# A graph layer's second walk: logits of two batches at a time, merges one batch later, five places for sums

### What does this kernel compute?

```python
# 6250 nodes, D = 256, second _gat_conv: heads = 1, out_ch = 256
h = (x @ W2).reshape(n, 1, 256)
a_src = jnp.sum(h * att_src[None], axis=-1)
a_dst = jnp.sum(h * att_dst[None], axis=-1)
e = jax.nn.leaky_relu(a_src[src] + a_dst[dst], 0.2)
m = jax.lax.stop_gradient(jax.ops.segment_max(e, dst, num_segments=n))
p = jnp.exp(e - m[dst])
denom = jax.ops.segment_sum(p, dst, num_segments=n)
alpha = p / denom[dst]
out = jax.ops.segment_sum(h[src] * alpha[..., None], dst, num_segments=n)
```

### What does the change do?

Logits are made for two batches (a unit) in every second step: TensorE spreads both batches into one bank (7), VectorE's five operations and ScalarE's exponential take 8 columns instead of 4. The bank that this sets free (6) becomes a fifth place for sums. `SW` has three buffers instead of two, `ST` four instead of three. Step n now merges batch n-1 instead of the last part of n-1 and the first of n; the second half of those merges stands between two of the logits' operations. TensorE waits for a semaphore of its own (`taken`) before it writes the spread bank again. The diff, cut to its core:

```diff
@@ -1137,27 +1137,31 @@
     RING = 6
     CHUNK = 3
     PAIRS = MIX["context"][1] + 1
-    SUMS = (0, 2, 4, 5)
-    assert SLOTS % B == 0
+    SUMS = (0, 2, 4, 5, 6)
+    SPREAD_AT = 7
+    SWS = 3
+    HOTS = 4
+    UNITS = NB // 2
+    assert SLOTS % B == 0 and NB % 2 == 0 and RING % 2 == 0
     with ExitStack() as st:
         sb, sem = allocator(st)
         place = carver(rings)
         G = place("w1_G", [P, RING, B, ROW2])
-        SW = place("w1_SW", [P, 2, B, P])
+        SW = place("w1_SW", [P, SWS, B, P])
         DR = sb("w1_DR", [P, 2, CHUNK, B * P], BF16)
         HS = place("w1_HS", [P, 2, ROW2])
-        ST = sb("w1_ST", [P, 3, B, P], BF16)
+        ST = sb("w1_ST", [P, HOTS, B, P], BF16)
         q = place("w1_q", [P, 2, QK])
         parts = sb("w1_parts", [P, TILES, 3, 2], BF16)
-        node = sb("w1_node", [P, 2, B, 2])
+        node = sb("w1_node", [P, 2, 2 * B, 2])
         rest = sb("w1_rest", [P, TILES, 2])
-        Z = sb("w1_Z", [P, 2, B, 1])
+        Z = sb("w1_Z", [P, 2, 2 * B, 1])
         PW = sb("w1_PW", [P, RING, B, 1])
...
@@ -1320,9 +1324,10 @@
 
         @block.scalar
         def _(act):
-            def weigh(n, r):
-                act.wait_ge(z_ready, n + 1)
-                act.activation(PW[:, r, :, :], Z[:, r % 2, :, :], ACT.Exp).then_inc(weighed, 1)
+            def weigh(u):
+                r = 2 * u % RING
+                act.wait_ge(z_ready, u + 1)
+                act.activation(PW[:, r:r + 2, :, :].rearrange("p r b h -> p (r b) h"), Z[:, u % 2, :, :], ACT.Exp).then_inc(weighed, 1)
 
             def keys(a):
                 def normal(t):
@@ -1444,37 +1449,36 @@
                     act.activation(xidx[:, :], SRC[:, bass.ds(s, 1)], ACT.Copy).then_inc(xstaged, 1)
             act.wait_ge(xz_ready, 1)
             act.activation(SELF[:, :, :], XZ[:, :, :], ACT.Exp).then_inc(self_ready, 1)
-            weigh(0, 0)
-            weigh(1, 1)
-
-            def step(n, r):
-                weigh(n + 2, (r + 2) % RING)
+            weigh(0)
+
+            def step(n):
+                if n % 2 == 0 and n // 2 + 1 < UNITS:
+                    weigh(n // 2 + 1)
 
...
         @block.tensor
         def _(pe):
-            def spread_nodes(b_, t=None):
-                n, r = b_.n, b_.slot(RING)
-                t = tiles_of(pe, b_) if t is None else t
-                pe.wait_ge(st_ready, n + 1)
-                if not isinstance(n, int) or n > 1:
-                    pe.wait_ge(z_ready, n - 1)
-                for (_, j, slots), at in zip(steps_of(b_), t):
-                    for b in slots:
-                        last = pe.matmul(PS[:, 6 + r % 2, b * 6:(b + 1) * 6], ST[:, r % 3, b, :],
-                                         parts[:, bass.ds(at, 1), :, :].rearrange("p a i b -> p (a i b)"), start=True, stop=True)
+            def spread_nodes(u):
+                for n in (2 * u, 2 * u + 1):
+                    t = tiles_of(pe, n)
+                    pe.wait_ge(st_ready, n + 1)
+                    if u > 0 and n == 2 * u:
+                        pe.wait_ge(taken, u)
+                    for (_, j, slots), at in zip(steps_of(n), t):
+                        for b in slots:
+                            c = (n % 2 * B + b) * 6
+                            last = pe.matmul(PS[:, SPREAD_AT, c:c + 6], ST[:, n % HOTS, b, :],
+                                             parts[:, bass.ds(at, 1), :, :].rearrange("p a i b -> p (a i b)"), start=True, stop=True)
                 last.then_inc(spread, 1)
 
             def sum_up(n, r, at, k, _, slots):
@@ -1482,17 +1486,17 @@
                 if not isinstance(n, int) or k > len(SUMS) - 1:
                     pe.wait_ge(merged, k + 2 - len(SUMS))
                 for b in slots:
-                    last = pe.matmul(PS[:, SUMS[at], 0:W], SW[:, r % 2, b, :], G[:, r, b, 1:1 + W], start=b == slots[0], stop=b == slots[-1])
+                    last = pe.matmul(PS[:, SUMS[at], 0:W], SW[:, n % SWS, b, :], G[:, r, b, 1:1 + W], start=b == slots[0], stop=b == slots[-1])
                 last.then_inc(summed, 1)
 
             def step(b, mixing=None, a=None):
                 n, r = b.n, b.slot(RING)
-                t, mine = tiles_of(pe, b.back(-3)) if b.among(NB - 3) else None, steps_of(b)
+                mine = steps_of(b)
                 seats = seats_of(b, len(SUMS))
                 for at, step_ in list(zip(seats, mine))[:len(mine) // 2]:
                     sum_up(n, r, at, *step_)
-                if b.among(NB - 3):
-                    spread_nodes(b.back(-3), t)
+                if n % 2 == 1 and (n + 3) // 2 < UNITS:
+                    spread_nodes((n + 3) // 2)
                 if mixing == "keys":
                     if a.fixed and a.base == 3:
                         pe.wait_ge(prepared, 2)
@@ -1621,8 +1625,8 @@
                     pe.matmul(PS[:, 0, 0:P], ones[:, :], diag[:, :], start=True, stop=False)
                     pe.matmul(PS[:, 0, 0:P], off[:, :], ident[:, :], start=False, stop=True).then_inc(spread_out, 1)
             pe.wait_ge(parts_ready, 1)
-            for n in range(3):
-                spread_nodes(At(None, RING, n))
+            spread_nodes(0)
+            spread_nodes(1)
             step(At(None, RING, 0))
             for b, mixing, a, phase in schedule(pe, 1, NB - 3):
                 step(b, mixing, a)
@@ -1631,8 +1635,7 @@
                 elif mixing == "queries":
                     queries(a, phase)
             for n in range(NB - 3, NB):
-                for at, step_ in zip(seats_of(n, len(SUMS)), steps_of(n)):
-                    sum_up(n, n % RING, at, *step_)
+                step(At(None, RING, n))
 
         @block.vector
         def _(dve):
@@ -1641,35 +1644,37 @@
             def turned_hot(b_):
                 u, v = divmod(b_.slot(2 * CHUNK), CHUNK)
                 dve.wait_ge(row_in[u], b_.round(2 * CHUNK) * 16 + 16)
-                if not b_.fixed or b_.base > 2:
-                    dve.wait_ge(spread, b_.n - 2)
-                dve.tensor_scalar(ST[:, b_.slot(3), :, :].rearrange("p b e -> p (b e)"), DR[:, u, v, :], lanes[:, 0:1], None, ALU.is_equal).then_inc(st_ready, 1)
-
-            def logits(n, r, rounds, between=lambda b: None):
-
-                dve.wait_ge(spread, n + 1)
-                dve.wait_ge(fetched[r], rounds * (16 * B) + 16 * B)
-                z = Z[:, r % 2, :, :]
-                dve.tensor_reduce(node[:, r % 2, :, :], PS[:, 6 + r % 2, 0:B * 6].rearrange("p (b i c) -> p b c i", b=B, i=3), X, ALU.add).then_inc(own, 1)
+                if b_.base >= HOTS:
+                    dve.wait_ge(spread, (b_.base - HOTS) // 2 + 1)
+                dve.tensor_scalar(ST[:, b_.base % HOTS, :, :].rearrange("p b e -> p (b e)"), DR[:, u, v, :], lanes[:, 0:1], None, ALU.is_equal).then_inc(st_ready, 1)
+
+            def logits(u, between=lambda c: None):
+
+                r = 2 * u % RING
+                dve.wait_ge(spread, u + 1)
+                dve.tensor_reduce(node[:, u % 2, :, :], PS[:, SPREAD_AT, 0:2 * B * 6].rearrange("p (b i c) -> p b c i", b=2 * B, i=3), X, ALU.add).then_inc(taken, 1)
+                dve.wait_ge(fetched[r], 2 * u // RING * (16 * B) + 16 * B)
+                dve.wait_ge(fetched[r + 1], 2 * u // RING * (16 * B) + 16 * B)
                 between(0)
-                dve.wait_ge(own, 4 * n + 1)
-                dve.tensor_tensor(z, G[:, r, :, 0:1], node[:, r % 2, :, 0:1], ALU.add).then_inc(own, 1)
+                z = Z[:, u % 2, :, :]
+                dve.wait_ge(taken, u + 1)
+                dve.tensor_tensor(z, G[:, r:r + 2, :, 0:1].rearrange("p r b h -> p (r b) h"), node[:, u % 2, :, 0:1], ALU.add).then_inc(own, 1)
                 between(1)
-                dve.wait_ge(own, 4 * n + 2)
+                dve.wait_ge(own, 3 * u + 1)
                 dve.scalar_tensor_tensor(z, z, SLOPE, z, ALU.mult, ALU.max).then_inc(own, 1)
                 between(2)
-                dve.wait_ge(own, 4 * n + 3)
-                dve.tensor_tensor(z, z, node[:, r % 2, :, 1:2], ALU.subtract).then_inc(own, 1)
-                dve.wait_ge(own, 4 * n + 4)
+                dve.wait_ge(own, 3 * u + 2)
+                dve.tensor_tensor(z, z, node[:, u % 2, :, 1:2], ALU.subtract).then_inc(own, 1)
+                between(3)
+                dve.wait_ge(own, 3 * u + 3)
 
                 dve.tensor_scalar(z, z, 1.0, None, ALU.min).then_inc(z_ready, 1)
-                between(3)
-
-            def scale(n, r, j):
-                dve.wait_ge(weighed, n + 1)
+
+            def scale(n, j):
+                dve.wait_ge(weighed, n // 2 + 1)
                 for b in (2 * j, 2 * j + 1):
-                    last = dve.tensor_scalar(SW[:, r % 2, b, :], iota_row[:, :], DST[:, bass.ds(n * B + b, 1)],
-                                             PW[:, r, b, :], ALU.is_equal, ALU.mult)
+                    last = dve.tensor_scalar(SW[:, n % SWS, b, :], iota_row[:, :], DST[:, bass.ds(n * B + b, 1)],
```

(107 more changed lines are left out.)

### What did one profiled run look like?

One profiled execution on the slowest core, in us unless ns is written; L12 is line 12 of the kernel. 1 busy time (PEld: TensorE's weight loads), 2 busy tenths in 40 slices (PEclk: granted clock), 3 DMA queues, 4 the chain that ended last, 5 costly groups with the idle time before them and its releaser, 6 DMA issues. The chain is left out here.

```text
span 3089.2 us, 46302 instructions
## 1 busy us (share of the span) xinstructions
PE 2430.0 (79%) x11245; PEld 1830.1 (59%) x11245; DVE 2348.7 (76%) x7089; ACT 1141.7 (37%) x4204; POOL 1818.3 (59%) x1892
## 2 busy tenths in 40 slices
PE   7768887888788778895777676677777775999998
PEld 6556666666566666683666454555555455667666
DVE  6799999999999999875777566677787776345345
ACT  5464444444444444341222111333333113343332
POOL 0267777777777777106777777777777745112111
PEclk9889999999999999997889887888888765999999
DMA  6478888888778788215666856544444444211310
GB/s 205 156 206 236 243 238 236 238 238 237 237 236 239 236 234 239 81 57 154 186 184 171 228 149 191 157 133 131 131 131 131 131 119 148 81 60 62 99 58 13
DMA packets 230864, 512.62 MB, mean 166 GB/s; under 512 B 49248, under 2 KB 116043, under 8 KB 230610
## 3 DMA queue, kind: packets, MB, share of 16 engines
q0 software_dynamic: 118128, 361.70, 41.2%
q1 hardware_dynamic: 97958, 134.64, 14.0%
q10 hardware_dynamic: 14524, 13.40, 1.3%
HBM read 463.94 MB, written 49.57 MB: 166 GB/s over the span
## 5 line engine op out<-in xcount | busy, mean ns | idle before, releaser
L1306 POOL DMA_INDIRECT weights<-table,SRC x880 | 844.4, 959 | 401.9 <-issue 260.5
L808 POOL DMA_INDIRECT w_G<-table,SRC x880 | 849.2, 965 | 327.5 <-issue 254.1
L910 PE MATMUL PS<-w_G,w_S 128*128 128x260 f32 x3520 | 855.2, 394 | 61.5 <-DVE ACC L986 60.9
L910 PEld LDWEIGHTS PS<-w_G,w_S 128*128 128x128 f32 x3520 | 654.2, 193 | 177.8 <-issue 73.6
L1485 PE MATMUL PS<-weights 128*128 128x257 f32 x1760 | 563.4, 463 | 52.1 <-issue 19.9
L1485 PEld LDWEIGHTS PS<-weights 128*128 128x128 f32 x1760 | 375.0, 231 | 141.1 <-issue 49.5
L841 ACT ACTIVATE w_G<-w_G 128x64 f32<-128x64 f32 x1760 | 444.3, 335 | 7.1
L979 DVE TENSOR_TENSOR w_G<-w_G,PS 128x512 f32<-128x512 f32 x660 | 431.7, 682 | 1.2 <-DVE ACC L992 0.6
L1325 ACT ACTIVATE w_PW<-w_Z 128x4 f32<-128x4 f32 x220 | 45.2, 205 | 824.1 <-DVE w_Z L1665 824.1
L986 DVE TENSOR_TENSOR ACC<-ACC,PS 128x520 f32 x464 | 318.6, 687 | 5.3 <-PE PS L910 1.4
L2431 POOL DMA_INDIRECT out<-Oe,who x64 | 70.9, 1108 | 397.1 <-DVEq L2476 366.0
(11 more groups left out here) (323 smaller groups left out, 3395.1 us busy)
## 6 DMA issues: line engine op xcount, KB each, us to landing
w_DR<-rows SPq DMA_DIRECT2D x146, 384.0 KB, 4.7
weights<-in_L_ffn_w SPq DMA_DIRECT2D x16, 1024.0 KB, 7.7
w_G<-table,SRC POOLq DMA_INDIRECT x880, 3.8
weights<-table,SRC POOLq DMA_INDIRECT x880
table<-ACC SPq DMA_DIRECT2D x49, 260.0 KB, 2.0
xbuf<-XR SPq DMA_DIRECT2D x8, 1040.0 KB, 10.2
XR<-xbuf SPq DMA_DIRECT2D x7, 1040.0 KB, 5.7
table<-row ACTq DMA_DIRECT2D x49, 129.0 KB, 2.2
```

Source lines behind the costliest of these rows:

```text
L808: pool.indirect_dma_start(G[:, r, b, :], None, table, IndexOn(ap=SRC[:, n * B + b:n * B + b + 1], axis=0)).then_inc(fetched[r], 16)
L910: last = pe.matmul(PS[:, 2 * at + a, 0:W // layer.banks], lhsT, rhs, start=b == slots[0], stop=b == slots[-1])
L1306: pool.indirect_dma_start(G[:, r, b, :], None, table, IndexOn(ap=SRC[:, n * B + b:n * B + b + 1], axis=0)).then_inc(fetched[r], 16)
```

### How fast was the old version?

| | before |
|---|---|
| median of 3 runs | 3088.39 us (3086.18 to 3088.93) |
| profiled execution, its own time | 3091.03 us |
| its span | 3089.2 us |
| TensorE / VectorE / ScalarE / GpSimd busy | 2430.0 / 2348.7 / 1141.7 / 1818.3 us |
| mean granted TensorE clock | 0.906 |

### What was expected?

The prediction took GpSimd's gathers to bound the second walk, where the change acts. It summed 3088.4 us + 2 for the walk's end - 0.5 for slightly fewer collisions with GpSimd = 3090 us, range 3085 to 3094.5.

### What happened to the run time?

Run time stayed within half a per cent, up by 0.20%.

| | before | after |
|---|---|---|
| median of 25 runs | 3087.41 us (3084.82 to 3091.61) | 3093.68 us (3089.37 to 3097.36) |
| ratio, 95% interval | | 1.0020 (1.0013 to 1.0026) |
| profiled execution, its own time | 3091.03 us | 3095.89 us |
| its span | 3089.2 us | 3094.2 us |
| TensorE / VectorE / ScalarE / GpSimd busy | 2430.0 / 2348.7 / 1141.7 / 1818.3 us | 2424.3 / 2248.8 / 1124.3 / 1819.7 us |

A forecast was written before the change was run, and what follows sets the result against it.

The forecast's parts named there:

- within 0.2%: Whole kernel: the case that the time stays within 0.2% of before, given a chance of 0.79.
- 2 us for the end of the walk: After the second walk's last gather: the last landing releases two batches, whose scales and merges add about 2 us.
- 0.5 us for fewer collisions: Second walk: slightly fewer collisions of VectorE's operations with GpSimd, taking 0.5 us off the time.
- slower by over 0.2%: Whole kernel: the case of a time over 0.2% longer, chance 0.11; its way was a ring stalling where mixing work is thick.
- GpSimd's gathers bound the walk: Second walk, about 1401 to 2523 us: GpSimd's gather sets the pace, 1.26 us each, and all 880 gathers stay.
- its ring of six batches would not stall: Second walk: sums and merges come later, but the six-deep ring leaves room for a batch or more, so GpSimd never stalls.
- 0.43 us a batch saved on VectorE: Second walk: halving five small operations saves about 0.43 us a batch, mostly becoming longer waiting, already 0.64 us a batch.
- two more pairs of scales: After the last landing in the second walk: two further pairs of scales follow, about 1.2 us.
- two or three more merges: After the last landing in the second walk: two or three further merges follow, 0.42 us each.
- strongest way to the other side: Second walk: halving the small VectorE operations takes 8 ns from each of 880 gathers, 7 us, giving 3083 us; no chance of its own.

### Why was the prediction right or wrong?

The prediction was 3090 us with a range of 3085 to 3094.5 us, most likely within 0.2% of before. The measured 3093.68 us lies in the range, near its upper end. That is in part luck. The prediction reckoned with 1.5 us more than before (2 us for the end of the walk, less 0.5 us for fewer collisions) and the change cost 6.3 us; the kernel before came out at 3087.41 us in 25 runs, 1.0 us under the three runs from which the prediction started. And 6.3 us are 0.203%, with an interval of 0.13 to 0.26%: on the line between "within 0.2%" (0.79) and "slower by over 0.2%" (0.11).

Main cause: the merges that come a batch later. With them put back to their old places, and the pairs, the shared bank, the five places and the buffers kept, the kernel took 0.2 us more than the kernel before (interval -2.2 to 3.4), where the whole change took 6.3 us more (4.0 to 8.0). The traces of the changed kernel and of the one with the merges put back differ by 3.5 us in the cost of the walk's 880 gathers, and by 1.5 us in the tail, the stretch from VectorE's first operation behind the last landing to the next stage. The converse, later merges alone in the kernel before, was not run.

- That GpSimd's gathers bound the walk, that its ring of six batches would not stall, and that 0.43 us a batch saved on VectorE would only lengthen its wait: right. VectorE was busy 100 us less, its wait for landings between 2000 and 2470 us grew from 59.4 to 93.1 us, and no gap between gathers passed 0.32 us.
- That the tail costs about 2 us: the mechanism was right, the size was off. It was 3.4 us. The prediction took two more pairs of scales (1.2 us) and two or three more merges at 0.42 us each. There were four more merges. One stands between the logits' operations and put 0.8 us ahead of the first sum; the three behind it, with the scales between them, took 2.6 us, for merges follow one another at 0.83 to 0.93 us and not at 0.42. Making only the last two batches of the kernel before wait together lengthened its tail by 2.9 us and its median by 2.9 us (interval -0.6 to 4.9); taking the last pair apart in the changed kernel shortened the tail by 2.2 us.
- That there would be 0.5 us fewer collisions with GpSimd: this is the step that failed. The walk's gathers cost 2.6 us more. The surplus (what gathers took beyond the undisturbed 0.945 us) did fall at the five small operations of the logits, from 1.1 to 0.1 us, but rose by 3.7 us at all others. The prediction counted how many small operations there are and took the rest as unchanged; what matters is which longer operations run at the moment a gather begins, and the new order of the merges changed that. Its strongest way to the other side, 7 us won because there are half as many small operations, failed with the same reasoning: they had 1.1 of the 10.2 us of surplus before, and no more to give back.

That VectorE's work lengthens gathers is shown: with three of its operations per tile cut from 256 columns to one, in a stretch in which VectorE waits, the cost of the 880 gathers fell by 3.7 us and the median came to 2.4 us over the kernel before in place of 6.3. That the order of the merges decides how often is supported by every trace: the four kernels with later merges and whole operations have a surplus of 12.5 to 14.0 us, the three with the old order 9.3 to 11.2 us. Why this order meets more gathers stays open. The guess that it is what stands directly behind a landing fell: with the one-hot moved ahead of the wait the surplus was 12.5 us, and with the merges moved behind the logits and the last pair taken apart too it was 14.0 us. Each kernel has one trace, so a difference of 1 us in the surplus says nothing.

The first and the last gather of the two profiled runs are only 1.6 us further apart after than before, not 2.6, for the memset at the walk's start held one gather for 4.02 us in the one and 2.78 us in the other. It began 0.25 us behind the start of the second gather in both; why it held the fourth gather in the one and the fifth in the other is open.

### What carries over to other kernels?

Where GpSimd's indirect DMAs set the pace, VectorE is not free even while it waits: look at the mean of one gather over hundreds, not only at its waits, and ask which VectorE operations on SBUF alone are running when a gather begins. Batching that halved cheap operations off the path won nothing here, and what is batched at the end of a loop comes due after the last landing; take the last batch apart, and cost the tail by the distance from one operation to the next, not by its busy time. When a change has several parts, put one back before tuning around the rest.

### What did the runs show of the hardware that was not expected?

In the eight traces a gather that began 0.15 us or more into one of VectorE's one-hots or 256- or 257-column operations on SBUF alone (0.3 to 0.5 us each) waited for the end of that operation, in 244 of 244 cases: it took up to 1.21 us in place of 0.945 us. Over the walk this costs 9 to 14 us of some 1110. The surplus equals the time from 0.12 us into the gather to the operation's end, to 0.015 us. Nearer to the operation's start most gathers got by (28% of those 0.05 to 0.15 us into it were lengthened, 3% of those under 0.05 us), and operations that start after the gather don't count. A memset of 6.27 us held one gather for 2.8 to 4.0 us and let one or two earlier ones by, so the rule is not whole. `scalar_tensor_tensor` with both tensors in SBUF did it as well as `tensor_scalar`, and so did the queries' division, a `tensor_tensor` with both tensors in SBUF (48 of the 48 gathers that began 0.05 to 0.15 us into it); the merge, a `tensor_tensor` of 257 columns with one operand in PSUM, did not, in 173 cases.

Merges into `ACC` that follow one another directly begin 0.83 us apart though each takes 0.42 us.
